# Gates, projections and weight splits of a linear-attention half, placed anew in its stages

### What is the reference?

```python
x = x + linear_attention(layernorm(x))   # 16 heads of 16; q, k through softplus + 1e-6, running sums of k v and k
x = x + ffn(layernorm(x))
x = x + softmax_attention(layernorm(x))  # causal, alibi, biases on q, k, v, out
x = x + ffn(layernorm(x))

# ffn: x seen as 64 steps of 64 rows, state c of 256 features
def step(c, xt):
    ft = sigmoid(xt @ wf.T + c @ uf.T + bf)
    it = sigmoid(xt @ wi.T + c @ ui.T + bi)
    gt = tanh(xt @ wc.T + c @ uc.T + bc)
    return ft * c + it * gt
h = tanh(x @ wo.T + c_final @ uo.T + bo)   # c_final is the state after all steps
```

### What was edited?

In the linear half, gates 0 to 7 of a batch come late in its stage (from step 94, six steps each) and gates 8 to 11 in the next stage, at steps 0, 24, 32 and 42; the last batch has all twelve in the last stage. O comes first in the stage and its input is turned into the buffer of the first layer norm; Q and K of the next batch move from steps 5 and 29 to 54 and 74, V from 25 and 37 to 66, x times Wo from 59 to 82. The high and low parts of the state are made by halves of the tokens, each as soon as its gates are done. Of phi on Q, VectorE does one instruction instead of two and GpSimd adds the constant. The FFN weights are split in stage 0 (steps 10, 14, 28, 46), out of another staging buffer, and mask rows and first state are set in that stage too. Layer norm of batch 1 is normalised at four steps.

```diff
+        if phase == 1 and 1 <= stage:
+            TURNS.append((phase, "o", stage - 1))
         if 0 <= stage + 1 < B:
             TURNS.append((phase, "ln1", stage + 1))
+        if phase == 2 and 1 <= stage:
+            TURNS.append((phase, "o", stage - 1))
         if 1 <= stage:
-            TURNS += [(phase, "o", stage - 1), (phase, "ln2", stage - 1)]
+            TURNS.append((phase, "ln2", stage - 1))
...
+GATE_STEPS = 6
+LATE_GATES = {unit: 94 + GATE_STEPS * unit for unit in range(8)}
+EARLY_GATES = {8: 0, 9: 24, 10: 32, 11: 42}
+LAST_GATES = {unit: 68 + GATE_STEPS * unit for unit in range(12)}
+
+
+def gates_from(b):
+
+    if b == B:
+        out = [(B - 1, unit, k) for unit, k in LAST_GATES.items()]
+    else:
+        out = [(b - 1, unit, k) for unit, k in LATE_GATES.items()]
+    out += [(b - 2, unit, k) for unit, k in EARLY_GATES.items()]
+    return [g for g in out if 0 <= g[0] < B]
+
+
+def turns_from(b):
+
+    return {"o": 8, "ln1": 20, "ln2": 54 if b == B else 62}
+
+
+def xw_from(b):
+    return 59 if b == B else 82
+
+
+QK_FROM, V_FROM, O_FROM = (54, 74), 66, 12
+SOFTPLUS = ((59, 60, 61), (66, 67, 69), (79, 80, 81), (85, 87, 89))
...
-        WS = [flat(ON[:, 4 * n:4 * n + 4, :]) for n in range(2)]
+        WS = [flat(XT2[n][:, :, :]).bitcast(F32) for n in range(2)]
...
-            def gate_piece(unit, bank, first, last):
+            def gate_piece(gb, unit, bank, first, last):
...
-                if unit == 0 and first == 0:
-                    pe.wait_ge(sem["state_split"], w.next("state_split"))
+                if first == 0 and (unit == 0 or unit == 6 and 0 < gb < B - 1):
+                    pe.wait_ge(sem["state_split"], w.next("state_split", 2 if gb == B - 1 else 1))
...
+            def fill(b, k):
                 nb, pb = b + 1, b - 1
+                at = turns_from(b)
+                if batch_in(pb):
+                    if at["o"] <= k < at["o"] + 4:
+                        part, n = (k - at["o"]) // 2, (k - at["o"]) % 2
+                        if k == at["o"]:
+                            pe.wait_ge(sem["o_low1"], 2 * (pb + 1))
+                        turn_part(ON, OL, part, n, general_for(("act", "dve")[n], ("xt_act", "xt_dve")[n]))
+                    if O_FROM <= k < O_FROM + 8:
+                        c, n = (k - O_FROM) // 2, (k - O_FROM) % 2
+                        if k == O_FROM:
+                            drain_general()
+                        if n == 0:
+                            held["bank"] = general_for("dve", "x3_done1")
+                        mm = by_token(held["bank"], O_, XT1, c, (n,))
+                        if n:
+                            mm.then_inc(sem["g_dve"], 1)
                 if batch_in(nb):
...
+                    if at["ln1"] <= k < at["ln1"] + 4:
+                        part, n = (k - at["ln1"]) // 2, (k - at["ln1"]) % 2
+                        if k == at["ln1"]:
+                            pe.wait_ge(sem["ln_low1"], 4 * norms_to(1, "ln1", nb))
                         turn_part(XN, XL, part, n, general_for(("act", "dve")[n], ("xt_act", "xt_dve")[n]))
...
+                    for e, k0 in enumerate(QK_FROM):
                         if k0 <= k < k0 + 8:
                             unit, piece = (k - k0) // 2, (k - k0) % 2
...
+                            if k == QK_FROM[0]:
+                                if not batch_in(b - 2):
+                                    drain_general()
                                 if nb == 0:
                                     pe.wait_ge(sem["w_split"], 1)
                             if piece == 0:
...
+                                held["bank"] = general_for("act", "pk_raw1")
                             mm = by_feature(held["bank"], (Q_, K_)[unit // 2], XT1, e, unit % 2,
                                             3 * piece, 3 * piece + 3)
                             if piece:
                                 mm.then_inc(sem["g_act"], 1)
...
+                    if V_FROM <= k < V_FROM + 8:
+                        c, n = (k - V_FROM) // 2, (k - V_FROM) % 2
                         if n == 0:
...
+                            held["bank"] = general_for("dve", "v_ready1")
+                            if nb == 0 and c == 0:
+                                pe.wait_ge(sem["w_split"], 2)
+                        mm = by_token(held["bank"], V_, XT1, c, (n,))
                         if n:
                             mm.then_inc(sem["g_dve"], 1)
...
+                if batch_in(pb):
+                    if at["ln2"] <= k < at["ln2"] + 4:
+                        part, n = (k - at["ln2"]) // 2, (k - at["ln2"]) % 2
+                        if k == at["ln2"]:
+                            pe.wait_ge(sem["ln_low1"], 4 * norms_to(1, "ln2", pb))
                         turn_part(XN, XL, part, n, general_for(("act", "dve")[n], ("xt_act", "xt_dve")[n]))
...
+                    if xw_from(b) <= k < xw_from(b) + 8:
+                        c, n = (k - xw_from(b)) // 2, (k - xw_from(b)) % 2
+                        if c == 0 and n == 0:
+                            if not batch_in(nb):
+                                drain_general()
                             if pb == 0:
                                 pe.wait_ge(sem["w_split"], 6)
                         if n == 0:
...
                         mm = by_token(held["bank"], WO, XT2, c, (n,))
                         if n:
                             mm.then_inc(sem["g_act"], 1)
...
+                for gb, unit, k0 in gates_from(b):
+                    if k0 <= k < k0 + GATE_STEPS:
+                        if k == k0:
                             held["bank"] = general_for("act", "gate")
...
+                        gate_piece(gb, unit, held["bank"], 2 * (k - k0), 2 * (k - k0) + 2)
 
             for s in STAGES:
                 linear_attention(s)
...
+                fill(s // BATCH, s % BATCH)
+                if s == B * BATCH + LAST_GATES[4] - 1:
...
+            def state_half(half):
+
+                if half:
+                    act.wait_ge(sem["gate_used"], w.next("gate_used"))
+                at = slice(half * CH, (half + 1) * CH)
+                nc.scalar.copy(CP[0][:, :, at], CS[:, :, at]).then_inc(sem["state_high"], 1)
...
+            def fill(b, k):
+                nb, pb = b + 1, b - 1
+                at = turns_from(b)
+                if batch_in(pb) and k in (at["o"] + 1, at["o"] + 3):
+                    turned_in(XT1, (k - at["o"]) // 2)
                 if batch_in(nb):
...
+                    if k in (at["ln1"] + 1, at["ln1"] + 3):
+                        turned_in(XT1, (k - at["ln1"]) // 2)
+                    if k == 50:
                         act.preload_act_table_set("natural_log_exp_and_others")
...
+                    for e, k0 in enumerate(QK_FROM):
+                        if k in range(k0 + 2, k0 + 10, 2):
+                            n = (k - k0 - 2) // 2
+                            raw_in(nb, 2 * e + n // 2, n % 2)
+                    for r, steps in enumerate(SOFTPLUS):
+                        if k in steps:
+                            softplus(nb, r, steps.index(k))
                 if batch_in(pb):
...
+                    if k in (at["ln2"] + 1, at["ln2"] + 3):
+                        turned_in(XT2, (k - at["ln2"]) // 2)
+                    if k in range(xw_from(b) + 2, xw_from(b) + 10, 2):
+                        c = (k - xw_from(b) - 2) // 2
                         act.wait_ge(sem[f"xw_stored{c % 2}"], w.next(f"xw_stored{c % 2}", 16))
                         nc.scalar.copy(XW[:, c % 2, :], general_in()).then_inc(sem["xw_out"], 1)
...
+                    if k == 92 and b < B:
+                        act.preload_act_table_set("exp_and_others")
+                for gb, unit, k0 in gates_from(b):
+                    if k == k0 + GATE_STEPS:
+                        gate_tanh(unit, general_of["act"].pop(0)[:, :])
+                if k == 55 and batch_in(b - 2):
+                    state_half(1)
+                if k == 139 and batch_in(pb) and b < B:
+                    state_half(0)
 
             for s in STAGES:
                 n, j = s // CHUNK, s % CHUNK
...
-            def split_weights(first, slot, stages, done):
-                for r, stage in enumerate(stages):
+            def split_weights(first, slot, stages, done, blocks=(0, 1)):
+                for r in blocks:
...
                 t = QK[:, r % 2, :]
-                step(dve.tensor_scalar(t, t, 0.0, PHI_EPS, ALU.max, ALU.add))
-                dve.tensor_tensor(KF[nb % 2][:, r // 2, :] if r % 2 else t, t, U, ALU.add).then_inc(sem["phi_done"], 1)
+                if r % 2:
+                    step(dve.tensor_scalar(t, t, 0.0, PHI_EPS, ALU.max, ALU.add))
+                    dve.tensor_tensor(KF[nb % 2][:, r // 2, :], t, U, ALU.add).then_inc(sem["phi_done"], 1)
+                else:
+                    dve.scalar_tensor_tensor(out=t, in0=t, scalar=0.0, in1=U, op0=ALU.max, op1=ALU.add
```

(178 more changed lines are left out.)

19 lines of the change are left out of this document (removed).

### What did one profiled run look like?

How to read it: one execution, slowest core, us unless ns; L and a number is a source line. 1 busy time by engine, 2 the same in 40 slices (tenths; PEclk the granted TensorE clock), 3 DMA queues, 4 the chain that set the end, 5 groups by cost and what they waited for, 6 DMA issues and landing times.

```text
span 2551.4 us, 58447 instructions
## 1 busy us (share of the span) xinstructions
PE 2128.6 (83%) x24737; PEld 1221.0 (48%) x24838; DVE 1689.3 (66%) x3766; ACT 1264.4 (50%) x2041; POOL 782.0 (31%) x658
## 2 busy tenths in 40 slices
PE   3558988888797886748889999999999999998963
PEld 1346565655565564424345444454444544444432
DVE  5546474656656454348878788788787888777327
ACT  2414334343424211213676667766677666766713
POOL 2132323414143011144424335243362432412110
PEclk8789989999999988877999999999999999999977
DMA  3201010101011011134414233142331322213063
GB/s 97 66 18 43 26 51 18 62 24 51 18 35 35 18 51 47 37 110 113 117 44 121 72 84 118 41 120 76 85 117 35 117 59 76 76 35 124 12 231 132
DMA packets 131541, 179.28 MB, mean 70 GB/s; under 512 B 9121, under 2 KB 95137, under 8 KB 131281
## 3 DMA queue, kind: packets, MB, share of 16 engines
q1 hardware_dynamic: 129104, 175.02, 22.6%
q10 hardware_dynamic: 2176, 0.52, 0.1%
HBM read 97.40 MB, written 77.59 MB: 69 GB/s over the span
## 4 chain that ended last, share of the span: by engine, by line
PE 63%; DVE 22%; ACT 7%; issue 4%; POOL 2%; DMA 1%; SPq 0%; DVEq 0%; POOLq 0%; ACTq 0%
PE general L893 11%; PE general L579 10%; PE out_of_heads L767 9%; DVE maxima L1443 8%; PE scores L722 6%; PE general L565 4%; PE general L904 4%; PE general L545 3%; PE turned_scores L736 3%; PE out_of_heads L653 3%; PE out_of_heads L663 2%; PE scores L611 2%; PE general L553 2%; PE out_of_heads L787 1%; PE scores L671 1%
## 5 line engine op out<-in xcount | busy, mean ns | idle before, releaser
L1443 DVE TENSOR_REDUCE maxima<-scores 128x1 f32<-128x512 f32 (+3 forms) x1536 | 795.3, 552 | 228.9 <-PE scores L698 117.8
L1092 ACT ACTIVATE probs_turned<-turned_scores 128x512 f32<-128x512 f32 x1152 | 679.6, 601 | 354.7 <-PE turned_scores L698 181.4
L722 PE MATMUL scores<-k_stacks,q_stacks 59*128 59x512 bf16 (+3 forms) x1536 | 444.4, 335 | 59.2 <-DVE maxima L1443 51.6
L736 PE MATMUL turned_scores<-q_stacks,k_stacks 61*128 61x512 bf16 (+3 forms) x1536 | 436.1, 329 | 9.4 <-ACT probs_turned L1092 9.4
L722 PEld LDWEIGHTS scores<-k_stacks,q_stacks 59*128 59x128 bf16 x1536 | 124.1, 94 | 285.8 <-DVE maxima L1443 218.1
L1765 POOL TENSOR_TENSOR ln_low<-ln 128x512 bf16<-128x512 f32 x128 | 138.4, 1088 | 286.6 <-DVE ln L1425 262.6
L1744 POOL TENSOR_SCALAR ln<-x_for_attention,ln_mean_var,ln_rstd 128x256 f32<-128x256 f32 x104 | 127.9, 1239 | 187.9 <-DVEq L1532 96.6
L1680 POOL TENSOR_TENSOR state_low<-state_doubled,state_high 128x2048 bf16<-128x2048 f32 x14 | 57.0, 4068 | 363.0 <-ACT state_high L1025 363.0
L1019 ACT ACTIVATE gate_tanhs<-general,feature_vectors 128x512 f32<-128x512 f32 x96 | 66.0, 687 | 204.4 <-PE general L579 200.2
L1408 DVE TENSOR_SCALAR reciprocals<-scores 128x16 f32<-128x16 f32 x64 | 11.1, 173 | 224.4 <-PE scores L671 224.3
L767 PE MATMUL out_of_heads<-probs_turned,values 128*17 128x512 f32 (+3 forms) x1536 | 154.6, 498 | 0.0
(11 more groups left out here) (252 smaller groups left out, 5347.8 us busy)
## 6 DMA issues: line engine op xcount, KB each, us to landing
x_after_attention<-x_residual SPq DMA_DIRECT2D x16, 1024.0 KB, 5.3
x_times_wo<-x_wo_out SPq DMA_DIRECT2D x64, 256.0 KB, 2.1
q_stacks<-q_stack SPq DMA_DIRECT2D x64, 256.0 KB, 4.7
k_stacks<-k_stack SPq DMA_DIRECT2D x64, 256.0 KB, 4.9
x_for_attention<-in_x SPq DMA_DIRECT2D x8, 1024.0 KB, 5.5
x_residual<-in_x SPq DMA_DIRECT2D x8, 1024.0 KB, 5.4
x_for_attention<-x_after_attention SPq DMA_DIRECT2D x8, 1024.0 KB, 5.5
ffn_h<-x_times_wo SPq DMA_DIRECT2D x32, 256.0 KB, 6.1
```

Source lines behind the costliest of these rows:

```text
L722: mx = pe.matmul(bank_s[:, first * P:(first + tiles) * P], QS[at_s:at_s + QROWS, r, i * P:(i + 1) * P], KS[at_s:at_s + QROWS, r, k0 * P:(k ...
L736: ex = pe.matmul(bank_t[:, first * P:(first + tiles) * P], KS[at_t:at_t + KROWS, r, j * P:(j + 1) * P], QS[at_t:at_t + KROWS, r, i0 * P:(i ...
L1092: nc.scalar.activation(PR[:, s % SLOTS, :], TB[s % 2][:, :], ACT.Exp).then_inc(sem["ex_taken"], 1)
L1443: r = dve.tensor_reduce(MP[:, gg % 2, g, at:at + 1], max_bank[m][:, first * P:(first + tiles) * P], AX.X, ALU.max)
```

### How fast was the old version?

| | before |
|---|---|
| time, median of 3 runs | 2549.57 us (2548.7 to 2551.46) |
| span of the profiled execution | 2551.4 us |
| PE busy | 2128.6 us (83%) |
| DVE busy | 1689.3 us (66%) |
| ACT busy | 1264.4 us (50%) |
| POOL busy | 782.0 us (31%) |
| granted clock of TensorE, mean | 0.932 |

### Faster or slower?

Faster: a run takes 3.4% less time than it did.

The kernel after takes 2462.25 us (median of 4) against 2549.14 us before: ratio 0.9658, 95% interval 0.9643 to 0.9673. One of the four runs, at 2850 us and a mean granted clock of 0.73, is left out of the ratio; the others took 2459.9 to 2463.0. The profiled execution has a span of 2461.2 us and a mean granted clock of 0.951.

The account below looks back on a forecast made before the run. The prediction held that TensorE bounds only part of each linear-half stage, the rest being thinly filled. From 2549.6 us it took 58 for the stages, 22 for the start and 9 for the end: 2460 us, range 2425 to 2500.

Parts of the forecast that it names:

- the one it named first: Linear half: four of twelve gates moved into the next stage's thin part, Q, K, V into the middle, fill TensorE; 58 us.
- Middle stages: Linear half: a stage goes from 115.7 to 106 us, 9 us each over some six and a half stages, 58 us.
- plus a few unfilled waits: Linear-half stage: waits left beyond TensorE work of about 100 to 104 us, giving a stage of 106 us.
- the other engines have room: Linear-half stages: engines besides TensorE are not full; VectorE is busy at most 33 of 40 us.
- The clock stays up: Linear-half stages: TensorE work is about 100 to 104 us once its granted clock, 0.91 in the thin window, stays up.
- Start: Before stage 0's first masks: moving weight splits, state and mask rows into stage 0 saves 20 us, taken as 22 with GpSimd's Q split.
- which I had put at a few: At the start: GpSimd's earlier Q split may give a few us beyond the 20 us of the moved splits.
- has slack on VectorE: Stage 0: VectorE has room to take in the weight splits, state and mask rows, 20 us moved from the start.
- End: End of stage 7: GpSimd's state split (4.05 us) leaves the chain and batch 6's last gates fill stage 8's waits; 9 us.
- The way to the other side: Linear half: earlier O turn, shared buffer and ScalarE and VectorE queues add 13 us over seven stages; 2560 us; slower 0.04.

### Why was the prediction right, and where its terms were off?

The forecast was 2460 us from three terms, and the kernel took 2462.25 (before: 2549.14). The main cause is the one it named first: in the first part of each middle stage waits for the other engines, not TensorE's work, set the time, and the four gates carried there from the crowded end run in what would be idle time. With all twelve gates put back into one stage, everything else as changed, the kernel took 2530.1 us, 68 of the 87 us lost again: the first three chunks, rid of the gates, still took 37.2 us instead of 38.5, with TensorE idle for 13 us of them, while the last three, at 100% busy, took 45.9 instead of 36.1. TensorE's work in a stage is the same in both (99.3 and 99.0 us busy in the stages shown), so the difference is idle time.

1. *Middle stages: 58 us, from 9 us a stage.* Measured 56.1 over stages 1 to 7. The total holds, the stage does not: I had taken it from 115.7 down to 106 us, and it takes 108.9. The step that failed is "plus a few unfilled waits". TensorE's work was sized nearly rightly (100 to 104 us forecast, 99 busy), but 9.9 us of idle time are left. TensorE's longest wait of a stage before was for VectorE's masks (5.8 us), which stood behind phi, V and the layer norm's steps in VectorE's queue. That the other engines have room, as was forecast, holds for their busy time, but it is for them that TensorE waits. After, no wait is longer than 2.4 us; the first line is the stage before, the others are the stage after (us in total, times, longest):

```profile
PE out_of_heads L653 <- DVE probs_turned L1390: 5.8, 1, 5.8
...
PE scores L644 <- DVE attention_out L1459: 2.8, 2, 2.4
PE out_of_heads L686 <- DVE probs_turned L1439: 2.6, 2, 1.3
```

   Most of the 9.9 us stand in chunks three and four, 5.7 us together. Of these, 1.3 are a wait for the masks and 1.5 one for ScalarE, which has softplus between its copies of Q and K. The largest wait, 2.4 us, comes where VectorE runs the second layer norm's normalisation in one stretch of 4.75 us in the chain of waits, with the division of the chunk before and so the next scores behind it.

```profile
416.29 4.75 DVE ln L1478 x8
421.04 0.09 DVE reciprocals L1457
...
421.97 0.38 PE scores L644 x2
```

   Stages 2 to 6 gave 7.2 us each and not 9; stages 1 and 7 gave 10.7 and 9.4. Stage 1 has only eight gates to do now and stage 8 sixteen; what stage 1 gains there is a shift, and stage 8 can take it since it waits for the second layer norm.

2. *The clock stays up.* It did: 0.98 over a middle stage, where the stage before had 0.93 to 0.97. By TensorE's busy time, which fell from 99.8 to 99.0 us a stage, it is a small part. It counts for more where matmuls stand in a chain: in the third chunk before, at a mean of 0.82, two groups of attention's matmuls took 1.91 and 1.75 us, and in the last part of the same stage 1.00 and 0.87. That chunk has 1.00 after, but the fourth has 0.90. The Trainium skill, TensorE: Matmul & The Clock Gate, section "What's actually happening", says that the throttled clock is the default and activity releases it. Two rows agree: in a middle stage after, the clock fell below 1.00 in one chunk alone, to 0.90, just behind one where TensorE had idled for 2.8 us, and with the gates in one stage it fell to 0.86 where TensorE idled for 5.6 of 11.9 us. Idle time alone does not settle it, since there the first chunk, with 5.2 us idle each time, had 1.00 in one stage and 0.69 in another.

3. *Start: 22 us from the moved splits.* Measured 19.2 to the end of stage 0, but made otherwise. 26.2 us came before the first chunk and stage 0 gave 7.0 back. With the splits put back at the start the kernel took 2475.2 us, and the first chunk came at 100.2 us instead of 83.9, so they are worth 16.3 there and cost stage 0 4.7. The other 9.9 us ahead of the first chunk, which I had put at a few, come from the rest that the change does at the start: GpSimd splits Q ahead of the layer norm of batch 1, phi on Q is one instruction, and that norm is normalised in pieces. These three were not tried apart. That stage 0 "has slack on VectorE" was wrong in part.

4. *End: 9 us.* Measured 13.9. The state's split has left the chain (7.3 us between the last chunk and O), the weight splits and the bias no longer stand ahead of the second layer norm's turn (5.6 us between O and that turn), and O took 5.4 us instead of 7.7 at a higher clock in the profiled execution (1.00; before 0.71), which the profiles of the experiments did not repeat.

5. *The way to the other side, new waits of 13 us a stage from the in-order queues,* did not come, and one of the layouts that were measured shows that the danger was real. With the gates in one stage and the state copied at the stage's end, the new order of Q, K, V and O needed 122.7 us a stage and 2566.8 us in all, more than the kernel before. Taking the state off the end is worth 5.8 us of that a stage, of which 1.3 stand in the fourth chunk with a lower clock. Carrying the gates is worth 8.0, although the fourth chunk, at a lower clock in the changed kernel, takes 1.6 us more there. Both together are more than the 7.2 us that a stage won, so the rest of the new order costs some 6.6 us by the difference of this layout from the kernel before. That is worked out and not isolated, since the gates are packed into 48 steps there and had 72 before.

6. The state by token halves, as such, is worth little: with both halves copied at once a stage took 109.2 us instead of 108.9.

### What carries over to other kernels?

Cut a stage into the pieces that its innermost chain repeats, and read TensorE's idle time of each: a piece that stays as long when filler is taken out (11.9 us with 6.3 busy, here) has room, and one that is busy throughout (15.7 of 15.7) pays for every matmul in full, so carry filler from the second kind to the first, over the stage's border if the data allow. The Trainium skill, Perfetto Trace Analysis, section "Optimization Strategy", says that where the most-contended engine changes over time, interleaving those regimes may help; this case agrees, with 8.0 us of a 117 us stage. When work is moved so, look at what each in-order queue will hold behind it: with the first half of the state copied at step 55 of the next stage instead of near its own stage's end, a stage took 0.3 us more, while with both halves behind the last gate (all gates in one stage) it took 5.8 us more, 4.6 of them in the chunk that waited for GpSimd.

### What was not expected?

The same stage of the same kernel has two lengths, which go with the granted clock in one chunk. With the gates in one stage the fourth chunk took 16.2 us at a clock of 1.00, with TensorE busy for 13.3; with the state put at the end of the stage too, the same chunk took 17.9 us at 0.90, with 14.9 busy for the same work. In the kernel with the splits put back at the start, one of five middle stages had the short form (107.2 us) and four the long one (108.9); its fourth chunk took 16.3 us at 1.00 in the short one and 17.9 at 0.90 in a long one, with TensorE idle for 3.0 us in both. So 1.6 us of a stage are the clock's, and they come or go without a change to that chunk.
